# The end of a two-layer kernel: eight pieces, two DMA queues, and two of the eight sums on POOL

## The chip, the cores and the metric

The kernel runs on one NeuronCore of one Trainium2 chip. The metric is device time in microseconds. An engine is named as the profile names it: PE (TensorE), DVE (VectorE), ACT (ScalarE), POOL (GpSimd), SP (SyncE, which only issues DMAs here).

## The reference

The input x has 8 sequences of 256 tokens with 128 numbers each, in float32. Two layers follow each other:

```python
x = _L0_cond_ref(x, ...)   # adapter per sequence: down, gelu, expert matrix, up, residual, layer norm
# _L1_cond_ref: layer norm, norm over time, style affine -> h_flat, then a mixture of experts
gates, idx = jax.lax.top_k(probs, TOPK)                       # TOPK = 2 of E = 8 experts
gates = gates / gates.sum(-1, keepdims=True)
hid = jax.nn.relu(jnp.einsum('nd,edf->nef', h_flat, exp_w1) + exp_b1)
eout = jnp.einsum('nef,efd->ned', hid, exp_w2) + exp_b2
y = jnp.einsum('ned,ne->nd', eout, combine)
return x + y.reshape(x.shape)
```

So every one of the 2048 tokens ends as x plus two gated expert rows. The change is in the place where that last line is computed.

## The kernel before

The kernel is written by hand, engine by engine, with semaphores between them. The order of each engine's work is the order of its code. There are no pools and no planner.

The first part (to about 70 us) computes the adapter and the norms in four groups `g` of two sequences each (`G = 4`, `GB = 2`), and leaves the residual `x1` in SBUF, laid out `[128, G, 4, 128]`: partition p holds, for each sequence `c`, the `H = 2` tokens p*2 and p*2+1. It also sorts the tokens by expert: POOL scatters each token's row to HBM (`rows`) with indirect DMAs.

The second part works through 39 tiles (`TILES`) of 128 rows, one expert for each tile. SP fetches a tile's weights and rows, PE transposes the rows (L919), multiplies by the first matrix (L928) and the second (L941), DVE adds the bias (L760), ACT multiplies by the gate (L505) and writes `ysb`, and POOL scatters the 128 result rows to the HBM tensor `ys` with an indirect DMA (L382). `ys` holds 4096 rows: the two rows of a token lie beside each other, so a sequence is one piece of 256 KB. `sent[i]` counts the landed scatters out of buffer `i` of 12 (`NY`).

The end is what the change touches. SP waits until all scatters have landed (L317), and then issues four loads of `ys` into the SBUF tile `y` (L321), one for a group of two sequences. DVE waits for a group's load (`ld_y[g]`), adds the first of the two expert rows to `x1` (L776), waits for that with `sum_done`, and adds the second (L778). SP waits for each group (`out_done`) and stores it to the result (L324). All eight DMAs are on SP's queue, the four loads ahead of the four stores. `stored` ends the program. ACT and POOL have nothing to do after the last tile.

Of the kernel before, what the change touches and what calls it, by code (L numbers as in the profile page):

```python
# [18 lines left out]
ALU = mybir.AluOpType  # L19
# [26 lines left out]
def full_after(tokens):  # L46

    return -(-(2 * tokens - E * (P - 1)) // P)


STAGES = [(G // 2, 0, full_after(G // 2 * N)), (G - 1, full_after(G // 2 * N), full_after((G - 1) * N)),
          (G, full_after((G - 1) * N), TILES)]
ROW = D + 2
NW, NX, NY = 6, 12, 12
LN_EPS, T_EPS, SOFTPLUS_EPS = 1e-5, 1e-8, 1e-8
# [26 lines left out]
def program(nc, x_t, ids, adapt, style, route, wpack, w2, out, rows, ys):  # L82
    ctx = ExitStack()
    with ctx:
# [126 lines left out]
        act_t = [sb(f"act_{i}", [P, FC, P]) for i in range(2)]  # L211
        yb2 = [sb(f"yb2_{i}", [P, D]) for i in range(2)]
        ysb = [sb(f"ysb_{i}", [P, D]) for i in range(NY)]
        y = sb("y", [P, G, GB, H, 2, D])

        zb = [bank(f"zb{i}") for i in range(2)]
        yb = [bank(f"yb{i}") for i in range(2)]
# [55 lines left out]
        z_done, act_a, act_d = sem("z_done"), sem("act_a"), sem("act_d")  # L273
        y_done, yb2_done, ysb_done = sem("y_done"), sem("yb2_done"), sem("ysb_done")
        sent = [sem(f"sent{i}") for i in range(NY)]
        ld_y = [sem(f"ld_y{g}") for g in range(G)]
        sum_done, out_done, stored = sem("sum_done"), sem("out_done"), sem("stored")

        def need(eng, s, value):

            if value > 0:
                eng.wait_ge(s, value)

        block = ctx.enter_context(nc.Block())

        @block.sync
        def _(sp):
            sp.dma_start(ids_sb[:, :], ids).then_inc(ld_ids, 16)
            sp.dma_start(xT[:, 0, :], x_t[:, 0, :]).then_inc(ld_xt[0], 16)
            sp.dma_start(xT[:, 1:G, :], x_t[:, 1:G, :]).then_inc(ld_xt[1], 16)  # L290
            sp.dma_start(route_sb[:, :], route).then_inc(ld_route, 16)

            sp.wait_ge(blank_done, 2)
            sp.dma_start(rows[BLANK], blank[:, :]).then_inc(blanked, 16)

            def fetch(j):
                _, (which, expert) = nc.values_load_multi_w_load_instructions(
                    table[0:1, j, :], engines=[mybir.EngineType.SP], min_val=0, max_val=BLANK,
                    skip_runtime_bounds_check_because=IN_RANGE)
                expert = nc.s_assert_within(expert, 0, E - 1, skip_runtime_bounds_check_because=IN_RANGE)  # L300
                need(sp, yb2_done, j - NW + 1)
                sp.dma_start(wst[j % NW][:, :], wpack[bass.ds(expert, 1)].rearrange("o p c -> p (o c)")).then_inc(ld_w[j % NW], 16)
                need(sp, ysb_done, j - NX + 1)
                need(sp, sent[j % NX], 16 * (j // NX))
                sp.dma_start(xrow[j % NX][:, :], rows[bass.ds(which, 1)].rearrange("o p c -> p (o c)")).then_inc(ld_row[j % NX], 16)

            for n, (g, t0, t1) in enumerate(STAGES):
                sp.wait_ge(table_done, n + 1)
                for h in range(g):
                    sp.wait_ge(scattered[h], 16 * 2 * TI)  # L310
                if g == G:
                    sp.wait_ge(blanked, 16 * (E + 1))
                for j in range(t0, t1):
                    fetch(j)

            for i in range(NY):
                sp.wait_ge(sent[i], 16 * len(range(i, TILES, NY)))  # L317
            y_v = ys.rearrange("(g c p h k) d -> g p c (h k d)", g=G, c=GB, h=H, k=2)
            out_v = out.rearrange("(g c) (p h) d -> g p c (h d)", g=G, h=H)
            for g in range(G):  # L320
                sp.dma_start(y[:, g].rearrange("p c h k d -> p c (h k d)"), y_v[g]).then_inc(ld_y[g], 16)  # L321
            for g in range(G):
                sp.wait_ge(out_done, g + 1)
                sp.dma_start(out_v[g], x1[:, g].rearrange("p (c h) d -> p c (h d)", h=H)).then_inc(stored, 16)  # L324
            sp.wait_ge(stored, 16 * G)

        @block.gpsimd
        def _(pool):
            gp = nc.gpsimd
            linked = [0]  # L330

            def link(ins):

                linked[0] += 1
                ins.then_inc(pool_link, 1)
                pool.wait_ge(pool_link, linked[0])

            gp.memset(w_sel[:, :, :], 0.0).then_inc(zeros_done, 1)
            gp.memset(rest[:, :, :], 0.0).then_inc(zeros_done, 1)
            link(gp.memset(hid[:, :, :], 0.0))  # L340
            gp.memset(hid[A:A + 1, :, :], 1.0).then_inc(zeros_done, 1)
            pool.wait_ge(zeros_done, 3)
            gp.memset(hid[HALF + A:HALF + A + 1, :, :], 1.0).then_inc(zeros_done, 1)
            pool.wait_ge(zeros_done, 4)
            gp.memset(M2[:, :, :], 0.0).then_inc(zeros_done, 1)
            gp.memset(blank[:, :], 0.0).then_inc(blank_done, 1)
            pool.wait_ge(blank_done, 1)
            gp.memset(blank[:, D:D + 1].bitcast(I32), NOBODY).then_inc(blank_done, 1)
            gp.memset(ones_b[:, :], 1.0).then_inc(consts_done, 1)

            pool.wait_ge(ld_ids, 16)
            link(gp.tensor_copy(sub_f[:, :], ids_sb[0:NSUBJ, B:2 * B]))
            link(gp.tensor_scalar(sub_w[:, :], sub_f[:, :], 0.0, float(NSUBJ), ALU.is_lt, ALU.mult))
            link(gp.tensor_tensor(sub_w[:, :], sub_w[:, :], sub_f[:, :], ALU.add))
            link(gp.tensor_scalar(sub_w[:, :], sub_w[:, :], 0.0, float(NSUBJ - 1), ALU.max, ALU.min))
            pool.wait_ge(ld_adapt, 16)
            gp.tensor_scalar(oh_s[:, :], sub_w[:, :], pid[0:NSUBJ, :], None, ALU.is_equal).then_inc(subj_onehot, 1)
            gp.tensor_tensor(ln_g2[:, :], cols[:, COL_LN_G:COL_LN_G + 1], cols[:, COL_LN_G:COL_LN_G + 1], ALU.mult).then_inc(ln_g2_done, 1)
            pool.wait_ge(ld_route, 16)
            gp.tensor_copy(before_b[:, :], part(route_sb, ROUTE, "before")).then_inc(consts_done, 1)  # L360
            gp.tensor_copy(region_b[:, :, :], region[0:1, None, :].to_broadcast([1, TI + 1, E])).then_inc(consts_done, 1)
            gp.tensor_copy(packed_rows[:, :, :, D:D + 1].rearrange("p n k c -> p (n k) c").bitcast(I32),
                           dest[:, :, None].bitcast(I32)).then_inc(consts_done, 1)

            def scatter(g):
                pool.wait_ge(rows_done, g + 1)
                pool.wait_ge(gate_done, 2 * (g + 1))
                pool.wait_ge(slot_done, g + 1)
                for n in range(2 * TI):
                    i, k = g * TI + n // 2, n % 2  # L370
                    gp.indirect_dma_start(  # L371
                        out=rows.rearrange("q p c -> (q p) c"),
                        out_offset=bass.IndirectOffsetOnAxis(ap=slot[:, i, k:k + 1].bitcast(U32), axis=0),
                        in_=packed_rows[:, i, k, :], in_offset=None).then_inc(scattered[g], 16)

            pool.wait_ge(consts_done, 4)
            for g in range(G):
                scatter(g)
            for j in range(TILES):
                pool.wait_ge(ld_row[j % NX], 16 * (j // NX + 1))  # L380
                pool.wait_ge(ysb_done, j + 1)
                gp.indirect_dma_start(  # L382
                    out=ys[:, :], out_offset=bass.IndirectOffsetOnAxis(ap=xrow[j % NX][:, D:D + 1].bitcast(U32), axis=0),
                    in_=ysb[j % NY][:, :], in_offset=None,
                    bounds_check=2 * TOK - 1, oob_is_err=False).then_inc(sent[j % NY], 16)

        @block.scalar
        def _(act):
# [120 lines left out]
            for j in range(TILES):  # L509
                if j + 1 < TILES:  # L510
                    relu(j + 1)
                gated(j)
                if j < E:
                    begin = act.value_load(tail[0:1, j:j + 1], min_val=j * REGION, max_val=j * REGION + TOK)
                    act.dma_start(rows.rearrange("q p c -> (q p) c")[bass.ds(begin, P)], blank[:, :]).then_inc(blanked, 16)

        @block.vector
        def _(dve):
# [251 lines left out]
                    relu(j + 1)  # L770
                take_y(j)

            for g in range(G):
                dve.wait_ge(ld_y[g], 16)
                yk = [y[:, g, :, :, k, :].rearrange("p c h d -> p (c h) d") for k in range(2)]
                v.tensor_tensor(x1[:, g], x1[:, g], yk[0], ALU.add).then_inc(sum_done, 1)  # L776
                dve.wait_ge(sum_done, g + 1)
                v.tensor_tensor(x1[:, g], x1[:, g], yk[1], ALU.add).then_inc(out_done, 1)  # L778

        @block.tensor  # L780
        def _(pe):
# [257 lines left out]
```

## Time and profile before

| what | value |
|---|---|
| time, median of 3 runs | 182.76 us (180.28 to 187.0) |
| time of the profiled execution | 182.02 us |
| span of the profiled execution, first to last instruction | 179.9 us |
| outside the span in that execution | 2.1 us |
| PE, DVE, POOL, ACT busy | 65%, 54%, 43%, 37% of the span |
| granted TensorE clock, mean | 0.809 of full |
| last scatter of `ys` starts | 165.6 us |
| first load of `ys` issued | 167.8 us |
| last DVE sum ends | 177.3 us |

The span is one execution. The rows further down have times in microseconds from the start of the span, so the last 12 us of them are the end that the change rewrites. The program spends about 2.1 us outside the span, which the metric has in it too.

### The profile page before, as it was taken

How to read it: one execution, taken by the hardware profiler on the slowest of the kernel's cores; microseconds unless marked ns; L12 is line 12 of the kernel's file. 1: busy time of each engine (PE TensorE's matmuls, PEld its weight loads, DVE VectorE, ACT ScalarE, POOL GpSimd, SP SyncE). 2: the span in 40 equal slices, each digit the busy share in tenths (PEclk: the TensorE clock that was granted, in tenths of full speed). 3: DMA queues.
4: the chain of work that ended last, by engine and by line, in shares of the span. 5: the costliest groups of instructions: out<-in, count | busy, mean ns of one | idle time of the engine just before them, and what ended most of it. 6: DMA issues, size and time to landing. Idle time of an engine off the chain costs nothing.

```text
span 179.9 us, 3550 instructions
## 1 busy us (share of the span) xinstructions
PE 117.0 (65%) x886; PEld 104.4 (58%) x886; DVE 97.3 (54%) x440; ACT 67.3 (37%) x195; POOL 76.9 (43%) x93
## 2 busy tenths in 40 slices
PE   0399985226403626039399899999999999993000
PEld 0165764115203524029389799899899999993000
DVE  1752989986474674053045555546555555552074
ACT  2046364733716333002045454444445445452000
POOL 8610000027737647547444445544454554556000
PEclk9999999655555555556969999999999999999555
DMA  5803900001101149711168989989888889800495
GB/s 126 311 12 73 393 2 4 0 0 59 48 30 44 59 109 290 234 28 63 44 140 248 277 242 232 242 238 256 219 224 235 237 228 258 223 28 2 100 395 205
DMA packets 18002, 27.71 MB, mean 154 GB/s; under 512 B 2985, under 2 KB 10286, under 8 KB 17856
## 3 DMA queue, kind: packets, MB, share of 16 engines
q1 hardware_dynamic: 14128, 19.84, 40.1%
q0 software_dynamic: 2272, 4.24, 6.9%
q10 hardware_dynamic: 1584, 3.42, 5.7%
q8 instruction: 8, 0.13, 0.3%
q14 instruction: 10, 0.08, 0.1%
HBM read 21.60 MB, written 6.33 MB: 155 GB/s over the span
## 4 chain that ended last, share of the span: by engine, by line
PE 52%; DVE 21%; issue 8%; DMA 7%; another core or an unknown queue 6%; ACT 2%; POOL 1%; POOLq 0%; ACTq 0%; SPq 0%; DVEq 0%
PE yb L941 18%; PE zb L928 10%; PE bA L928 5%; PE bB L928 5%; DMA xT<-x_t 4%; PE yb L822 3%; DVE st L569 3%; PE tb L919 3%; DMA y<-ys 2%; PE bA L829 2%; DVE x L594 2%; DVE xg L587 2%; DVE st_t L604 2%; DVE x L778 2%
## 5 line engine op out<-in xcount | busy, mean ns | idle before, releaser
L382 POOL DMA_INDIRECT ys<-ysb,xrow x39 | 38.3, 983 | 40.1 <-issue 30.0
L371 POOL DMA_INDIRECT rows<-packed_rows,slot x32 | 31.1, 971 | 45.9 <-issue 36.5
L941 PE MATMUL yb<-w_sb,act 128*128 x312 | 42.1, 279 | 0.1
L941 PEld LDWEIGHTS yb<-w_sb,act 128*128 128x128 f32 x312 | 38.7, 195 | 0.3 <-issue 0.3
L499 ACT ACTIVATE act<-zb,wst 128x128 f32<-128x128 f32 x78 | 23.9, 356 | 18.7 <-PE zb L928 12.4
L505 ACT ACTIVATE ysb<-yb,xrow 128x128 f32<-128x128 f32 x39 | 15.7, 402 | 37.7 <-DVE yb L760 29.0
L928 PE MATMUL zb<-hT,wst 128*128 128x128 f32 x156 | 25.3, 286 | 4.2 <-issue 3.9
L928 PEld LDWEIGHTS zb<-hT,wst 128*128 128x128 f32 x156 | 21.5, 199 | 5.3 <-issue 5.3
L760 DVE TENSOR_TENSOR yb<-yb,wst 128x128 f32<-128x128 f32 x39 | 11.4, 291 | 16.6 <-issue 10.4
L754 DVE TENSOR_SCALAR act<-bA,wst 128x128 f32<-128x128 f32 x40 | 12.2, 347 | 12.7 <-PE bA L928 11.6
L754 DVE TENSOR_SCALAR act<-bB,wst 128x128 f32<-128x128 f32 x38 | 11.6, 347 | 11.1 <-PE bB L928 11.1
L928 PE MATMUL bA<-hT,wst 128*128 128x128 f32 x80 | 12.7, 282 | 0.0
L829 PE MATMUL bA<-style_sb,h 128*128 128x8 f32 x32 | 6.7, 337 | 8.9 <-ACT h L433 8.9
L928 PE MATMUL bB<-hT,wst 128*128 128x128 f32 x76 | 12.3, 287 | 0.0
L829 PEld LDWEIGHTS bA<-style_sb,h 128*128 128x128 f32 x32 | 6.3, 294 | 9.6 <-ACT h L433 9.6
L919 PE MATMUL tb<-adapt_sb,xrow 128*128 128x128 f32 x39 | 11.1, 291 | 0.8 <-issue 0.8
L747 DVE COPY hT<-tb 128x128 f32<-128x128 f32 x39 | 10.9, 282 | 0.9 <-issue 0.6
L928 PEld LDWEIGHTS bA<-hT,wst 128*128 128x128 f32 x80 | 11.0, 199 | 0.0
L928 PEld LDWEIGHTS bB<-hT,wst 128*128 128x128 f32 x76 | 10.8, 205 | 0.0
L822 PE MATMUL yb<-adapt_sb,hn 128*128 128x128 f32 x16 | 5.4, 419 | 6.2 <-ACT hn L417 3.6
L855 PE MATMUL bB<-used_b,before_b 128*128 128x1 bf16 x3 | 0.6, 185 | 12.3 <-DVE used_b L668 12.3
L822 PEld LDWEIGHTS yb<-adapt_sb,hn 128*128 128x128 f32 x16 | 2.9, 183 | 8.7 <-issue 7.1
(145 smaller groups left out, 154.2 us busy)
## 6 DMA issues: line engine op xcount, KB each, us to landing
wst<-wpack SPq DMA_DIRECT2D x39, 322.0 KB
xrow<-rows SPq DMA_DIRECT2D x39, 65.0 KB
w_sb<-w ACTq DMA_DIRECT2D x1, 2048.0 KB, 7.7
y<-ys SPq DMA_DIRECT2D x4, 512.0 KB, 5.3
result<-x SPq DMA_DIRECT2D x4, 256.0 KB, 2.3
xT<-x_t SPq DMA_DIRECT2D x1, 768.0 KB, 8.5
ys<-ysb,xrow POOLq DMA_INDIRECT x39
rows<-blank ACTq DMA_DIRECT2D x8, 65.0 KB
```

What stands on the lines that cost most here:

```text
L371: gp.indirect_dma_start(out=rows.rearrange("q p c -> (q p) c"), out_offset=bass.IndirectOffsetOnAxis(ap=slot[:, i, k:k + 1].bitcast(U32), ...
L382: gp.indirect_dma_start(out=ys[:, :], out_offset=bass.IndirectOffsetOnAxis(ap=xrow[j % NX][:, D:D + 1].bitcast(U32), axis=0), in_=ysb[j % ...
L499: sc.activation(act_t[j % 2][:, f, :], z_act[j % 2][:, f * P:(f + 1) * P], ACT.Relu, bias=b1[:, f:f + 1]).then_inc(act_a, 1)
L505: sc.activation(ysb[j % NY][:, :], yb2[j % 2][:, :], ACT.Copy, scale=xrow[j % NX][:, D + 1:D + 2]).then_inc(ysb_done, 1)
L747: v.tensor_copy(hT[j % 2][:, :], tb[j % 2][:, 0:P]).then_inc(hT_done, 1)
L754: v.tensor_scalar(act_t[j % 2][:, f, :], z_dve[j % 2][:, (f - 2) * P:(f - 1) * P], b1[:, f:f + 1], 0.0, ALU.add, ALU.max).then_inc(act_d, 1)
L760: v.tensor_tensor(yb2[j % 2][:, :], yb[j % 2][:, 0:D], wst[j % NW][:, WPACK["b2"][0]:WPACK["b2"][1]], ALU.add)\
L822: last = te.transpose(yb[g % 2][:, i * P:(i + 1) * P], hn[g % 2][:, i, :], ident)
L829: last = te.matmul(logit_ps(g)[:, i, :], h2[g % 2][:, i * P:(i + 1) * P], rw_sb, start=True, stop=True)
L919: te.transpose(tb[j % 2][:, 0:P], xrow[j % NX][:, 0:D], ident).then_inc(rowT_done, 1)
L928: mm = te.matmul(z, wst[j % NW][:, f * P:(f + 1) * P], hT[j % 2][:, :], start=True, stop=True)
L941: mm = te.matmul(yb[j % 2][:, 0:D], act_t[j % 2][:, f, :], mine[:, f, :], start=(f == 0), stop=(f == FC - 1))
```

## The change

The end is cut into eight pieces of one sequence each instead of four of two. A function `finish` runs on two queues: SP takes the pieces 0, 2, 4, 6 and ACT the pieces 1, 3, 5, 7, each with its loads and its stores. Both wait for all the scatters first. The sums of the pieces 2 and 5 (`POOL_SUMS`) go to POOL, the other six stay on DVE. Both queues wait at the end for all eight stores.

```diff
+POOL_SUMS = [2, 5]
...
-        y = sb("y", [P, G, GB, H, 2, D])
+        y = sb("y", [P, B, H, 2, D])
...
+        def finish(eng, first):
+
+            for i in range(NY):
+                eng.wait_ge(sent[i], 16 * len(range(i, TILES, NY)))
+            mine = range(first, B, 2)
+            for c in mine:
+                eng.dma_start(y[:, c].rearrange("p h k d -> p (h k d)"), ys.rearrange("(c p h k) d -> c p (h k d)", c=B, h=H, k=2)[c])\
+                   .then_inc(ld_y[c], 16)
+            for c in mine:
+                if c in POOL_SUMS:
+                    eng.wait_ge(out_p, POOL_SUMS.index(c) + 1)
+                else:
+                    eng.wait_ge(out_v, [d for d in range(B) if d not in POOL_SUMS].index(c) + 1)
+                eng.dma_start(out.rearrange("c (p h) d -> c p (h d)", h=H)[c], chunk(c).rearrange("p h d -> p (h d)")).then_inc(stored, 16)
+            eng.wait_ge(stored, 16 * B)
...
-            for i in range(NY):
-                sp.wait_ge(sent[i], 16 * len(range(i, TILES, NY)))
-            y_v = ys.rearrange("(g c p h k) d -> g p c (h k d)", g=G, c=GB, h=H, k=2)
-            out_v = out.rearrange("(g c) (p h) d -> g p c (h d)", g=G, h=H)
-            for g in range(G):
-                sp.dma_start(y[:, g].rearrange("p c h k d -> p c (h k d)"), y_v[g]).then_inc(ld_y[g], 16)
-            for g in range(G):
-                sp.wait_ge(out_done, g + 1)
-                sp.dma_start(out_v[g], x1[:, g].rearrange("p (c h) d -> p c (h d)", h=H)).then_inc(stored, 16)
-            sp.wait_ge(stored, 16 * G)
+            finish(sp, 0)
...
+            pool.wait_ge(x1_done, TI * G)
+            for n, c in enumerate(POOL_SUMS):
+                pool.wait_ge(ld_y[c], 16)
+                gp.tensor_tensor(chunk(c), chunk(c), y[:, c, :, 0, :], ALU.add).then_inc(sum_p, 1)
+                pool.wait_ge(sum_p, n + 1)
+                gp.tensor_tensor(chunk(c), chunk(c), y[:, c, :, 1, :], ALU.add).then_inc(out_p, 1)
...
+            finish(act, 1)
...
-            for g in range(G):
-                dve.wait_ge(ld_y[g], 16)
-                yk = [y[:, g, :, :, k, :].rearrange("p c h d -> p (c h) d") for k in range(2)]
-                v.tensor_tensor(x1[:, g], x1[:, g], yk[0], ALU.add).then_inc(sum_done, 1)
-                dve.wait_ge(sum_done, g + 1)
-                v.tensor_tensor(x1[:, g], x1[:, g], yk[1], ALU.add).then_inc(out_done, 1)
+            mine = [c for c in range(B) if c not in POOL_SUMS]
+            for n, c in enumerate(mine):
+                dve.wait_ge(ld_y[c], 16)
+                v.tensor_tensor(chunk(c), chunk(c), y[:, c, :, 0, :], ALU.add).then_inc(sum_v, 1)
+                dve.wait_ge(sum_v, n + 1)
+                v.tensor_tensor(chunk(c), chunk(c), y[:, c, :, 1, :], ALU.add).then_inc(out_v, 1)
```

How the instructions stand on the engines, at the end of the program. In these rows `x` is the tile `x1`, `y` is what was loaded, `yb_0` is a buffer of `yb2`, and `result` is the output. First DVE, before:

```order
L760 TENSOR_TENSOR yb_0<-yb,wst 128x128 [waits ysb_done,y_done]
L776 TENSOR_TENSOR x<-x,y 128x512 [waits ld_y0]
L778 TENSOR_TENSOR x<-x,y 128x512 [waits sum_done]
L776 TENSOR_TENSOR x<-x,y 128x512 [waits ld_y1]
L778 TENSOR_TENSOR x<-x,y 128x512 [waits sum_done]
```

DVE in the changed kernel, from the same place, to the end:

```order
L796 TENSOR_TENSOR x<-x,y 128x256 [waits ld_y0]
L798 TENSOR_TENSOR x<-x,y 128x256 [waits sum_v]
L796 TENSOR_TENSOR x<-x,y 128x256 [waits ld_y1]
L798 TENSOR_TENSOR x<-x,y 128x256 [waits sum_v]
L796 TENSOR_TENSOR x<-x,y 128x256 [waits ld_y3]
L798 TENSOR_TENSOR x<-x,y 128x256 [waits sum_v]
L796 TENSOR_TENSOR x<-x,y 128x256 [waits ld_y4]
L798 TENSOR_TENSOR x<-x,y 128x256 [waits sum_v]
L796 TENSOR_TENSOR x<-x,y 128x256 [waits ld_y6]
L798 TENSOR_TENSOR x<-x,y 128x256 [waits sum_v]
L796 TENSOR_TENSOR x<-x,y 128x256 [waits ld_y7]
L798 TENSOR_TENSOR x<-x,y 128x256 [waits sum_v]
```

DVE had eight sums of 512 columns and has twelve of 256. The pieces 2 and 5 are missing there, and stand on POOL behind its last scatter:

```order
L394 DMA ys<-ysb,xrow 4096x128 [waits ysb_done,ld_row2]
L401 TENSOR_TENSOR x<-x,y 128x256 [waits ld_y2,x1_done]
L403 TENSOR_TENSOR x<-x,y 128x256 [waits sum_p]
L401 TENSOR_TENSOR x<-x,y 128x256 [waits ld_y5]
L403 TENSOR_TENSOR x<-x,y 128x256 [waits sum_p]
L85 UNCONDITIONAL_BRANCH
```

POOL ended with the scatter before. ACT ended with its last tile's gate (L505 before, L523 now), and behind it there is now:

```order
L523 ACTIVATE ysb<-yb_0,xrow 128x128 [waits sent2,yb2_done]
L295 DMA y<-ys 128x512 [waits sent6,sent7,sent5,sent8,sent4,sent9,sent3,sent10,sent2,sent11,sent1,sent0]
L295 DMA y<-ys 128x512 x3
L302 DMA result<-x 128x256 [waits out_v] x2
L302 DMA result<-x 128x256 [waits out_p]
L302 DMA result<-x 128x256 [waits out_v]
L85 UNCONDITIONAL_BRANCH [waits stored]
```

The last store of ACT's queue, piece 7, stands behind the store of piece 5, which waits for POOL.

## Rows read from the trace of the kernel before

**Rows 1.** The page: span, and busy time of each engine.
```profile
span 179.9 us, 3550 instructions
...
PE 117.0 (65%) x886; PEld 104.4 (58%) x886; DVE 97.3 (54%) x440; ACT 67.3 (37%) x195; POOL 76.9 (43%) x93
```

**Rows 2.** The chain of waits, 160 to 180 us: start, us, what.
```profile
165.59 2.12 DMA ys<-ysb,xrow
...
167.83 3.99 DMA y<-ys
...
171.84 0.70 DVE x L776
...
172.57 0.69 DVE x L778
173.26 0.64 DVE x L776
...
176.61 0.69 DVE x L778
```

**Rows 3.** Stretches of the end: us, busy by engine, PEclk, DMA share, GB/s.
```profile
168.75:170.25 1.50, 0.00 (x0) 0.00 (x0) 0.00 (x0) 0.00 (x0) 0.00 (x0) 0.50 0.87 130
170.25:171.75 1.50, 0.00 (x0) 0.00 (x0) 0.00 (x0) 0.00 (x0) 0.00 (x0) 0.50 1.04 401
171.75:173.25 1.50, 0.00 (x0) 0.00 (x0) 1.37 (x3) 0.00 (x0) 0.00 (x0) 0.50 1.06 410
173.25:174.75 1.50, 0.00 (x0) 0.00 (x0) 1.47 (x4) 0.00 (x0) 0.00 (x0) 0.50 1.05 389
```

**Rows 4.** Instructions by tile, `y`: SP's loads, issue ns, first and last start, landing.
```profile
L321 SPq DMA_DIRECT2D y<-ys x4: 388/466/469, 167.8 to 169.3; - x4
...
DMA to landing us min/median/max: 4.0/5.3/6.6
```

**Rows 5.** Instructions by tile, `result`: SP's stores, and their landing.
```profile
L324 SPq DMA_DIRECT2D result<-x x4: 372/376/378, 173.3 to 177.3; - x4
...
DMA to landing us min/median/max: 2.1/2.3/3.2
```

**Rows 6.** Groups by line and shape, DVE: count, busy us, mean ns, idle before.
```profile
L760 DVE TENSOR_TENSOR yb<-yb,wst 128x128 f32<-128x128 f32 x39 | 11.4, 291 | 16.6 <-issue 10.4 <-remote 4.8 <-PE yb L941 1.4
...
L778 DVE TENSOR_TENSOR x<-x,y 128x512 f32<-128x512 f32 x4 | 2.8, 692 | 0.1
```

**Rows 7.** Line L515: the eight DMAs that ACT issues before, ns.
```profile
L515 ACTq DMA_DIRECT2D rows<-blank x8: 339/359/387, 90.8 to 105.9; - x8
```

**Rows 8.** Groups by line and shape, POOL.
```profile
L382 POOL DMA_INDIRECT ys<-ysb,xrow x39 | 38.3, 983 | 40.1 <-issue 30.0 <-ACT ysb L505 10.2
...
L345 POOL MEMSET M<- 128x1024 f32 x1 | 1.0, 956 | 0.1
...
L338 POOL MEMSET w_sel<- 128x512 f32 x1 | 0.5, 524 | 0.3 <-POOLq L1032 0.3
```

**Rows 9.** Order of time, 3 to 9 us, DVE and POOL beside each other.
```profile
3.66 0.98 DVE L529 CAST dom_f<-ids_sb 128x8 f32<-128x8 int32 x1 [3.66 <-DMA ids_sb<-ids]
3.66 0.95 POOL L343 MEMSET hid<- 1x1024 f32 x1
4.67 0.96 POOL L345 MEMSET M<- 128x1024 f32 x1
4.67 1.12 DVE L530 TENSOR_SCALAR dom_c<-dom_f 128x8 f32<-128x8 f32 x1
...
6.47 0.15 DVE L538 TENSOR_SCALAR inval<-valid 32x8 f32<-32x8 f32 x1
...
6.65 0.19 POOL L354 TENSOR_TENSOR sub_w<-sub_w,sub_f 32x8 f32<-32x8 f32 x1
...
6.66 0.47 DVE L542 TENSOR_TENSOR w_masked<-adapt_sb,m_e 128x256 f32<-128x256 f32 x1
...
7.50 0.40 DVE L547 TENSOR_TENSOR rest<-adapt_sb,inval 32x256 f32<-32x256 f32 x1
7.63 0.32 POOL L358 TENSOR_TENSOR ln_g<-adapt_sb 128x1 f32<-128x1 f32 x1
```

More of the change, by code:

```diff
@@ L275, in program @@
         sent = [sem(f"sent{i}") for i in range(NY)]
-        ld_y = [sem(f"ld_y{g}") for g in range(G)]
-        sum_done, out_done, stored = sem("sum_done"), sem("out_done"), sem("stored")
+        ld_y = [sem(f"ld_y{c}") for c in range(B)]
+        sum_v, out_v, sum_p, out_p, stored = sem("sum_v"), sem("out_v"), sem("sum_p"), sem("out_p"), sem("stored")
         def need(eng, s, value):
@@ L282, in need, with chunk @@
                 eng.wait_ge(s, value)
+        def chunk(c):
+            return x1[:, c // GB, c % GB * H:(c % GB + 1) * H, :]
+        def finish(eng, first):
[12 more added lines that the diff above has]
+            eng.wait_ge(stored, 16 * B)
         block = ctx.enter_context(nc.Block())
```

## The prediction

> **What bounds the end now.** Read the chain of waits first, because the busy shares say little here: PE is busy 65% of the span and DVE 54% [rows 1], but nothing of PE's work is in the last 12 us. The chain [rows 2] is one line of work. The last scatter of `ys` starts at 165.59 and has landed 2.12 us later. SP issues the first load at 167.83, and DVE can start 3.99 us later, at 171.84. From there DVE works without a hole: a sum starts at 171.84, the second of the same group at 172.57, the next group at 173.26, and the last sum runs from 176.61 to 177.30. The span ends at 179.9, 2.6 us after that, and 2.1 us of it is the last store [rows 5].
>
> Then read what the DMA engines do in that time. The stretches [rows 3] show 130 GB/s from 168.75 to 170.25, and about 400 GB/s with a DMA share over 1.0 in the three stretches behind it. So the DMA engines are full while DVE is full. The four loads land between 4.0 and 6.6 us after their issue [rows 4]: the first at 167.83 + 4.0 = 171.8, the last at 169.3 + 6.6 = 175.9. That is one group each (175.9 - 171.84) / 3 = 1.35 us, and a group costs DVE 173.26 - 171.84 = 1.42 us for the first and (177.30 - 173.26) / 3 = 1.35 us for each of the others. Loads and sums go at the same pace, and both bind. An end that starts earlier or goes finer gains only if both of them allow it.
>
> **The queues.** Nothing moves ahead of 167.8 us: the tile loop is the same, and the 12 waits of ACT for `sent` end with the same landing as SP's. ACT has nothing queued behind these waits but its own loads and stores, and nobody else waits for it. SP issued four loads of 512 KB at 0.47 us each [rows 4]; now each queue issues four of 256 KB, on ACT at 0.36 by its nearest row [rows 7]. The bytes are the same 2 MB of loads and 1 MB of stores through the same DMA engines, which are full already. So I take the rate as it is: 512 KB each 1.35 us. The two queues take turns, so pieces 0 and 1 land together when 512 KB have moved, at 171.84, where group 0 did; 2 and 3 at 173.2; 4 and 5 at 174.55; 6 and 7 at 175.9. That a piece is smaller brings nothing at the head, because its partner of the other queue goes beside it.
> By the Trainium skill, page "DMA: Bandwidth & Descriptors", section "Issuing engines are not separate DMA queues", DMAs of all queues interleave on the same DMA engines, and a second issuing engine saves only issue time. By that rule the sum has no term for the second queue either.
>
> **The price of a sum on DVE.** No row has 128x256 from two plain tiles. 512 columns take 692 ns and 128, with one input in PSUM, take 291 [rows 6], so a column costs (692 - 291) / 384 = 1.04 ns and 256 columns 291 + 128 x 1.04 = 425 ns. The two nearest sums of 256 columns took 0.40 and 0.47 us [rows 9], which are the bounds. Between the two sums of a piece the wait costs 0.04 us (172.57 - 171.84 - 0.69), and the next piece overlaps by as much as 0.06. So a piece is 2 x 0.43 - 0.02 = 0.84 us on DVE, against 0.675 for half of a group: the smaller size costs 0.16 us for each piece. Six pieces are 5.04 us, eight would be 6.7.
>
> **The price of a sum on POOL.** POOL has no large sum before. Its small one (32x8) took 0.19 us [rows 9], which is mostly fixed. A pass over 512 more columns costs 956 - 524 = 432 ns in the memsets [rows 8], 0.84 ns a column. One pass for 256 columns gives 0.19 + 0.22 = 0.41 us as the low end. Two passes, one for each input, give 0.62, three 0.83, the high end. I take 0.62, since the operation reads two tiles.
> The page "GPSIMD Engine Reference" of the Trainium skill, section "3.1 Elementwise — side-by-side cycle accounting", gives 4497 ns for such an add of 2048 columns. An estimate in proportion from that is 0.56 us, by which the sum below would be 0.2 us lower.
>
> **Both at once.** This is the term that decides. In the rows at the start [rows 9], DVE's cast of 8 columns takes 0.98 us and its next one 1.12, while others of 8 columns take 0.15. The first begins at 3.66 with POOL's memset of 0.95 us, the second at 4.67 with POOL's memset of 0.96, and each ends just after it. Two engines that shared nothing would not do that. With sums it goes the other way round at 7.63: POOL's one-column operation takes 0.32 us, against 0.19 for its sum of 8 columns, and ends 0.05 us after DVE's 256-column sum of two SBUF tiles has ended (7.90). Against it stands one case: at 6.65 POOL's sum of 8 columns starts a hundredth before DVE's, and both have their ordinary length. That is also what a first come, first served lock of the port would show. I forecast that DVE's and POOL's sums exclude each other.
> The Trainium skill, page "SBUF — State Buffer", section "Who interferes with whom", states this rule: "A DVE instruction with two SBUF inputs contends with a GpSimd instruction that reads SBUF", and whoever comes second waits for the whole instruction. By that rule the whole POOL sum counts, the upper of the two values below, 183.9 us.
>
> **The sum with exclusion.** From 171.84 on something is always ready: by 173.2 DVE has done not quite two pieces, and then POOL's first piece is there too. The work goes one behind the other: 6 x 0.84 + 4 x (0.62 + 0.04) = 7.68 us, so the last sum ends at 179.52, 2.22 later than 177.30. If POOL's fixed 0.19 lies outside the lock, as the 0.05 us at 7.95 suggests, it is 5.04 + 4 x 0.43 = 6.76, an end at 178.60, 1.30 later. The last store is now 128 KB and no longer 256: at 400 GB/s that is 0.33 us less. A last store queued behind POOL's piece costs 0.37 of issue [rows 5] at most, and is likely out of the way. The result is +1.9 or +0.97; I take the middle, +1.4. Against the 182.02 us of the profiled execution that is **183.4 us**. With the bounds of POOL's price: 0.41 with its fixed part outside gives 5.92 us and +0.1, 182.15; 0.83 wholly inside gives 8.52 and +2.7, 184.8. That execution lies 0.74 under the median of 182.76, and the runs go from 180.28 to 187.0. About 2% (3.65 us) is what this measurement can tell from no change.
>
> **Rivals.**
> - *No exclusion.* POOL's two pieces (1.3 us each) run beside DVE's and end before 176. DVE is then held by landings: 6 and 7 come together at 175.9, it needs 1.68 us for both and ends at 177.58, +0.28. With the store's -0.33 it is -0.05: 182.0 us. For it: the case at 6.65. Against: the casts.
> - *The queues do help.* From 168.75 to 170.25 only 130 GB/s moved, at 400 the same bytes take 0.5 us, so 1.0 us of the head is lost to something other than bandwidth, and two queues may have more in flight. And if one queue gets ahead, only one piece is left at 175.9: DVE ends at 176.74, -0.56, and with the store -0.9. Without exclusion that gives 181.1, with the whole head 180.1. Against: the first loads were issued within 2 us of each other on one queue and the DMA share in that stretch is already 0.87.
> - *Slower by over 2%.* A POOL sum is much dearer than its passes, and DVE waits for each. The place is pieces 2 and 5; the price that decides is 1.1 us for one: then the row of work is 5.04 + 4 x 1.1 = 9.5 us, +4.0 - 0.33. POOL's scatter (0.98) and its 1024-column memset (0.96) [rows 8] come near to it, but a 256-column sum would have to be 1.1 of them.
> - *The change doesn't do what it says.* The piece 7 is stored behind piece 5, which waits for POOL. If POOL's sums are late, taking work off DVE is worth nothing, and the end is POOL's: with each POOL sum waiting for one of DVE's, piece 5 is done last, with the ends of the forecast, and its chance is in that of the forecast.
>
> **Chances.** Exclusion 0.52 (182.2 to 184.8), no exclusion 0.28 (182.0), the queues help 0.13 (180.1 to 181.1), a dear POOL 0.07 (186 and more). The range is 180.8 to 186.0: it takes in all cases but the last and half of the third, and on both sides the scatter of a median of few runs. Faster by over 2% needs -3.65 us of a 12 us end, which no case gives; scatter alone leaves 0.04. Slower by over 2%: 0.07 for the dear POOL and 0.03 for scatter on top of exclusion, 0.10. Within 2%: 0.86.
>
> **What the profile of the changed kernel would show.** DVE's 256-column sums at 0.43 us where POOL is idle, and at 0.8 or more, or preceded by a hole, where POOL sums: that is exclusion, and if they stay at 0.43 it is refuted. POOL's sums at 0.4 to 0.8 us. The first two pieces landing together at 171.8 and the last two together at 175.9, or not. The last sum ending at 178.6 to 179.5. A chain of waits that goes through POOL's sums. The prediction is wrong if DVE's last sum ends before 177.3, or if the stretch at 168.75 moves over 200 GB/s.

## The result, and the profile after

The changed kernel is slower. The ratio of its time to that of the kernel before is 1.0152, with a 95% interval of 1.0084 to 1.022; whether it is slower by over 2% is left open by that. The runs that the ratio compares average 180.6 us before and 183.4 us now, so the change costs +2.8 us (1.5 to 4.0). Of the ten runs of each kernel, four before and six of the changed one were in a slower state, which the ratio leaves out; with them the medians are 181.54 and 187.9 us, and the profiled execution of the changed kernel (184.94 us) was in it too. A second profile of the same kernel, at the end of the experiments, has the same end.

The span of the profiled execution is 183.0 us. Part of the difference between two executions lies ahead of the end, in the tile loop, which is the same code: the first load of `ys` was issued at 168.18 here and at 167.83 before. So everything below counts from that first issue to the end of the span: **before 179.9 - 167.83 = 12.1 us, after 183.0 - 168.18 = 14.8 us, +2.75**. That is the ratio's 2.8 us, so the end is enough to explain the result.

The order of time at the end of the changed kernel (start, us, engine, line):

```profile
168.18 1.76 SPq L295 DMA_DIRECT2D y<-ys  x4
168.20 1.81 ACTq L295 DMA_DIRECT2D y<-ys  x4
172.01 0.43 DVE L796 TENSOR_TENSOR x<-x,y 128x256 f32<-128x256 f32 x1 [7.73 <-DMA y<-ys]
...
172.81 0.42 DVE L796 TENSOR_TENSOR x<-x,y 128x256 f32<-128x256 f32 x1
...
173.26 0.42 DVE L798 TENSOR_TENSOR x<-x,y 128x256 f32<-128x256 f32 x1
173.31 0.95 POOL L401 TENSOR_TENSOR x<-x,y 128x256 f32<-128x256 f32 x1 [6.40 <-DMA y<-ys]
173.62 0.93 DVE L796 TENSOR_TENSOR x<-x,y 128x256 f32<-128x256 f32 x1
...
174.35 0.78 POOL L403 TENSOR_TENSOR x<-x,y 128x256 f32<-128x256 f32 x1
174.58 0.83 DVE L798 TENSOR_TENSOR x<-x,y 128x256 f32<-128x256 f32 x1
175.27 0.72 POOL L401 TENSOR_TENSOR x<-x,y 128x256 f32<-128x256 f32 x1
175.34 0.94 DVE L796 TENSOR_TENSOR x<-x,y 128x256 f32<-128x256 f32 x1
176.07 0.78 POOL L403 TENSOR_TENSOR x<-x,y 128x256 f32<-128x256 f32 x1
176.31 0.83 DVE L798 TENSOR_TENSOR x<-x,y 128x256 f32<-128x256 f32 x1
...
178.30 0.42 DVE L798 TENSOR_TENSOR x<-x,y 128x256 f32<-128x256 f32 x1
```

See two things. Where POOL rests, a sum of DVE is 0.42 us and a piece 0.80 (172.01 to 172.81). The four sums of DVE that have a sum of POOL beside them are 0.83 to 0.94: POOL and DVE take turns, one sum each, and a turn of both (from the end of one POOL sum to the end of the next) takes 0.86 us. And DVE has no hole from 172.01 to 178.72, a line of 6.71 us. The last sum ends 10.54 us after the first issue, against 177.30 - 167.83 = 9.47 before: +1.07.

That leaves 2.75 - 1.07 = 1.7 us that is neither a load nor a sum. It lies behind the last sum: 183.0 - 178.72 = 4.3 us, against 179.9 - 177.30 = 2.6 before [rows 2]. What SP's queue waits for there, changed kernel (us in total, times, longest):

```profile
SPq L85 <- PEq L85: 2.3, 1, 2.3
SPq L85 <- DMA result<-x: 2.2, 1, 2.2
```

Before, the same view has these two rows:

```profile
SPq L84 <- DMA result<-x: 1.8, 1, 1.8
...
SPq L84 <- PEq L84: 0.2, 1, 0.2
```

After the last store has landed, SP waits 2.3 us more, at the barrier with which the block ends (L85, L84 before: the line that opens the program's context), and it waited 0.2 before. The name PEq doesn't say who came late: PE's own drain was over at 164.0, as the next rows show. Who came late stands in the instructions of that one line, on each engine's own queue (duration in ns, min/median/max, then first and last start in us):

```profile
L85 POOLq EVENT_SEMAPHORE  x2: 17/17/17, 182.8 to 182.9; - x2
L85 PEldq DRAIN  x1: 1000/1000/1000, 163.0 to 163.0; - x1
L85 POOLq DRAIN  x1: 6720/6720/6720, 176.0 to 176.0; - x1
L85 DVEq DRAIN  x1: 464/464/464, 178.3 to 178.3; - x1
...
L85 SPq DRAIN  x1: 7/7/7, 180.7 to 180.7; - x1
L85 ACTq DRAIN  x1: 8/8/8, 180.7 to 180.7; - x1
L85 SPq EVENT_SEMAPHORE  x1: 17/17/17, 182.9 to 182.9; - x1
```

Each engine ends with a drain, the instruction that stands behind its last work at the end of the block. SP and ACT reach theirs at 180.7, when all stores have landed. POOL's starts at 176.0, but takes 6.72 us, to 182.7; POOL signals at 182.8, SP at 182.9 (the EVENT_SEMAPHORE rows), and the span ends at 183.0. POOL's last sum ended at 176.07 + 0.78 = 176.85: **the drain is over 5.9 us behind it**. Before, it was the same 5.9 us, but they were hidden:

```profile
L84 POOLq DRAIN  x1: 7482/7482/7482, 165.0 to 165.0; - x1
```

POOL's last scatter ended at 165.59 + 0.98 = 166.57, the drain at 172.5, 5.9 us later and 7 us before the last store had landed (SP's drain at 179.7). In the changed kernel POOL's last work lies 10.3 us later in the program, and its drain became the last thing in it. Without the drain the end would be about 12.7 us (an estimate: SP's drain at 180.7, and 0.2 us for the barrier, from 168.18), 0.6 us more than before. The drain makes it 14.8.

What the chain of waits says here is worth a look, because it leads astray. For the changed kernel it ends so (start, us, what):

```profile
177.51 0.42 DVE x L798
177.93 0.35 DVE x L796
...
178.30 0.42 DVE x L798
```

It follows the sums and stops at the last one. Neither POOL nor a drain is in it, although the last 2.1 us before the barrier opens are POOL's.

The loads (instructions by tile `y`, as in rows 4):

```profile
L295 SPq DMA_DIRECT2D y<-ys x4: 332/430/433, 168.2 to 169.5; - x4
L295 ACTq DMA_DIRECT2D y<-ys x4: 358/454/455, 168.2 to 169.6; - x4
...
DMA to landing us min/median/max: 3.8/5.3/6.7
```

The first lands 3.8 us after its issue, and 4.0 before; 512 KB in two halves are nearly as late as in one.

### The profile page after: what moved, and what is told of

Read it like the earlier page. It is cut to its first block, busy times and chain, and to the rows that moved or that the text cites. A ratio compares the mean times of both kernels' runs of the same rounds, so it can differ in the third digit from the quotient of the medians.

```text
span 183.0 us, 3574 instructions
## 1 busy us (share of the span) xinstructions
PE 117.0 (64%) x886; PEld 104.5 (57%) x886; DVE 98.3 (54%) x444; ACT 67.4 (37%) x195; POOL 80.4 (44%) x97
## 4 chain that ended last, share of the span: by engine, by line
PE 46%; DVE 22%; DMA 10%; issue 9%; another core or an unknown queue 6%; SPq 3%; ACT 2%; POOL 1%; POOLq 0%; DVEq 0%
PE yb L961 14%; PE zb L948 9%; PE bA L948 4%; PE bB L948 4%; DMA xT<-x_t 3%; DMA xrow<-rows 3%; PE yb L842 3%; DVE st L589 3%; PE tb L939 2%; DMA y<-ys 2%; PE bA L849 2%; DVE x L798 2%; DVE x L614 2%; DVE x L796 2%
## 5 line engine op out<-in xcount | busy, mean ns | idle before, releaser
L523 ACT ACTIVATE ysb<-yb,xrow 128x128 f32<-128x128 f32 x39 | 15.7, 401 | 38.1 <-DVE yb L780 34.6
L774 DVE TENSOR_SCALAR act<-bA,wst 128x128 f32<-128x128 f32 x40 | 12.2, 345 | 12.8 <-PE bA L948 10.6
L948 PE MATMUL bA<-hT,wst 128*128 128x128 f32 x80 | 12.7, 282 | 0.0
L948 PE MATMUL bB<-hT,wst 128*128 128x128 f32 x76 | 12.2, 285 | 0.0
L875 PE MATMUL bB<-used_b,before_b 128*128 128x1 bf16 x3 | 0.6, 184 | 12.3 <-DVE used_b L688 12.3
```

Of the source, the lines that this page charges most:

```text
L523: sc.activation(ysb[j % NY][:, :], yb2[j % 2][:, :], ACT.Copy, scale=xrow[j % NX][:, D + 1:D + 2]).then_inc(ysb_done, 1)
L774: v.tensor_scalar(act_t[j % 2][:, f, :], z_dve[j % 2][:, (f - 2) * P:(f - 1) * P], b1[:, f:f + 1], 0.0, ALU.add, ALU.max).then_inc(act_d, 1)
L948: mm = te.matmul(z, wst[j % NW][:, f * P:(f + 1) * P], hT[j % 2][:, :], start=True, stop=True)
```

## The experiments

All ratios are to the kernel before, measured beside it on the same chip, with their 95% intervals in brackets. A time with a plus sign is the ratio turned into us. "End" is the time from the first load's issue to the end of the span in the profiled execution (12.1 us before, 14.8 changed).

**All eight sums on DVE.** Two queues and eight pieces stay, POOL does nothing:

```diff
-POOL_SUMS = [2, 5]
+POOL_SUMS = []
```

> The changed kernel with all eight pieces summed by DVE and POOL doing nothing behind its last scatter (POOL_SUMS empty). Theory of the drain (the program ends only when POOL's drain, some 5.9 us long, is over, and it starts from POOL's last sum): with POOL idle at the end the drain is over by about 173 and the last store ends the program. DVE needs 8 x 0.80 = 6.4 us from 172.0, so the last sum ends near 178.4, about where it does in the changed kernel (178.7), and the span ends 2.2 us later, 180.6 to 180.9: about +0.9 us against before, and some 2 us less than the changed kernel. Rival (exclusion alone costs the time, the end of the block is not POOL's): then this kernel gains only what the sums gain, 0.3 us, against the changed kernel, and stays at about +2.4.

Measured: 1.0036 (0.9996 to 1.0076), +0.65 us, which the interval doesn't tell from nothing; end 182.6 - 170.38 = 12.2 us. All 16 sums take 0.42 us (mean 424 and 418 ns), the last ends at 180.41, 10.0 us after the issue. The drain of POOL:

```profile
L85 POOLq DRAIN  x1: 7308/7308/7308, 167.7 to 167.7; - x1
```

It is over at 175.0, behind POOL's last scatter by the same 5.9 us (168.14 + 0.98 = 169.12), and SP's last wait for the barrier is 0.2 us again. So the sums on POOL cost most of the loss: 2.1 us of it by the ratios, 2.6 by the ends. The last sum of this kernel is only 0.5 us earlier than in the changed kernel, but its end is 2.6 us shorter: the other 2.1 us are the drain.

**The kernel before, with one small memset on POOL at the end.** Nothing else is changed:

```diff
+        late = sb("late", [P, 1])
...
+            pool.wait_ge(ld_y[G - 1], 16)
+            gp.memset(late[:, :], 0.0)
```

> The kernel before with one POOL instruction more: a memset of one column of an unused tile, behind a wait for the last load (about 175.9). It touches no port that matters and nobody waits for it. Theory of the drain: POOL's last instruction ends near 176.0 and no longer at 166.6, its drain ends 5.9 us later near 181.9, and the span becomes about 182.2, +2.3 us against before. Rival (the drain's length before was only the wait for the scatters' descriptors or for the barrier, and is short behind a memset): +0.0 us.

Measured: 1.0183 (1.0121 to 1.0246), +3.3 us (2.2 to 4.5); end 181.7 - 167.58 = 14.1 us, 2.0 more than before. A memset of 0.10 us for which nobody waits makes the kernel before about as slow as the changed one. It took no time from DVE: the last sum ends at 176.94, 9.4 us after the issue, as before. Order of time, and POOL's drain:

```profile
175.53 0.10 POOL L388 MEMSET late<- 128x1 f32 x1 [9.21 <-DMA y<-ys]
```

```profile
L84 POOLq DRAIN  x1: 5998/5998/5998, 175.5 to 175.5; - x1
```

The memset ends at 175.63, the drain at 181.5, 5.9 us later, and SP was through with its last store, and in its own drain, at 179.3. SP's wait for the barrier is 2.4 us, against 0.2 before: the trace has 2.2 us of drain. The ratio says 1.3 us more than the 2.0 of the end.

**The same memset early.** POOL waits for the first load:

```diff
-            pool.wait_ge(ld_y[G - 1], 16)
+            pool.wait_ge(ld_y[0], 16)
```

> As the kernel with the late memset, but POOL waits for the first load (171.8) and not for the last. The drain is over 5.9 us later, near 177.8, while the last store lands near 179.4, so it is covered: 0.0 us against before (the late one gave +3.3). Rival (any POOL instruction behind the scatters costs the end something, since it is the wake-up and not the drain): +1 or more.

Measured: 1.0067 (1.0018 to 1.0115); end 180.3 - 168.62 = 11.7 us. POOL's drain:

```profile
L84 POOLq DRAIN  x1: 5998/5998/5998, 172.3 to 172.3; - x1
```

It is over at 178.3, and SP's comes at 180.1: covered, and the end is no longer than before. The ratio is 1.2 us over 1 all the same (0.3 to 2.1), which is what the rival of this run expected. So the time doesn't refute that rival; only the trace speaks against it, since it has nothing of 1.2 us at the end. The late memset has such a rest too (1.3 us), and the difference of the two ratios, 2.1 us, is the size of the drain. Where the rest comes from stays open.

**POOL only writes.** In the changed kernel POOL's four sums become memsets of the same 256 columns, and the sums of pieces 2 and 5 are left out:

```diff
-                gp.tensor_tensor(chunk(c), chunk(c), y[:, c, :, 0, :], ALU.add).then_inc(sum_p, 1)
+                gp.memset(chunk(c), 0.0).then_inc(sum_p, 1)
```

> The changed kernel, but POOL writes zeros over its pieces 2 and 5 with memsets (same place, same waits) and reads nothing; the sums of these two pieces are left out. If exclusion is a matter of POOL's reads beside DVE's two inputs, every DVE sum is 0.42 to 0.43 us, none 0.8 or more, and the last sum ends near 177.3 to 177.6. If any POOL work on SBUF excludes DVE's sums, one DVE sum beside each memset is stretched by 0.2 to 0.3. In both cases the drain behind POOL's last memset (near 175.2) should set the end near 181.3, about +1.5 us against before; without the drain theory it would be near +0.1.

Measured: 1.0125 (1.0056 to 1.0195), +2.3 us; end 187.3 - 173.44 = 13.9 us. Order of time where POOL and DVE meet:

```profile
178.44 0.31 POOL L401 MEMSET x<- 128x256 f32 x1 [6.25 <-DMA y<-ys]
178.76 0.43 DVE L796 TENSOR_TENSOR x<-x,y 128x256 f32<-128x256 f32 x1
...
178.80 0.31 POOL L403 MEMSET x<- 128x256 f32 x1
179.22 0.42 DVE L798 TENSOR_TENSOR x<-x,y 128x256 f32<-128x256 f32 x1
```

DVE's sum and POOL's memset run in the same 0.3 us and neither is stretched. So it is POOL's reading that excludes DVE's sums of two SBUF tiles, not its writing. (DVE's cast and the operation behind it in rows 9 were stretched beside memsets; they are not sums of two tiles.) The rule that the prediction cited from the Trainium skill, page "SBUF — State Buffer", section "Who interferes with whom", says the same of POOL instructions that only write, and the trace agrees: 0.43 beside a memset, 0.83 to 0.94 beside a sum. The exclusion is gone, the drain isn't: POOL's last memset ends at 181.14, its drain at 187.0:

```profile
L85 POOLq DRAIN  x1: 6227/6227/6227, 180.8 to 180.8; - x1
```

SP's drain comes at 185.0, and most of the loss is still there: the end is 1.8 us longer than before, where I had expected +1.5. The last sum ends 9.6 us after the issue, as expected.

**POOL's sums alone.** DVE's sums are cut to one column; the other columns of its six pieces stay without their expert rows:

```diff
-                v.tensor_tensor(chunk(c), chunk(c), y[:, c, :, 0, :], ALU.add).then_inc(sum_v, 1)
+                v.tensor_tensor(chunk(c)[:, 0, 0:1], chunk(c)[:, 0, 0:1], y[:, c, 0, 0, 0:1], ALU.add).then_inc(sum_v, 1)
```

> The changed kernel with DVE's twelve sums cut to one column each, so that POOL's four sums of 256 columns run alone; the other columns of DVE's six pieces stay without their expert rows. In the changed kernel POOL's sums took 0.72 to 0.95 us beside DVE's, and DVE's took 0.83 to 0.94 instead of 0.42. Exclusion, with POOL holding the port for 0.44 us and waiting for DVE in the rest: alone each takes 0.55 to 0.6 us. If POOL's own length is the 0.78 us seen there, it stays at 0.78. The drain theory gives the end 5.9 us behind POOL's last sum in either case: POOL's sums end at 174.55 + 1.2 = 175.8 and the span is near 182.0.

Measured in a single execution: 185.77 us; end 183.8 - 168.97 = 14.8 us. Order of time:

```profile
174.17 0.72 POOL L401 TENSOR_TENSOR x<-x,y 128x256 f32<-128x256 f32 x1 [6.45 <-DMA y<-ys]
174.43 0.47 DVE L796 TENSOR_TENSOR x<-x,y 128x1 f32<-128x1 f32 x1 [0.99 <-DMA y<-ys]
...
176.97 0.72 POOL L403 TENSOR_TENSOR x<-x,y 128x256 f32<-128x256 f32 x1
177.01 0.70 DVE L798 TENSOR_TENSOR x<-x,y 128x1 f32<-128x1 f32 x1
```

POOL needs 0.72 us for 256 columns, not the 0.55 to 0.6 that I expected: both theories of this run had the size wrong. The exclusion shows in its purest form. A sum of one column, 0.16 us elsewhere, takes 0.47 and 0.70, and ends with POOL's (174.90 and 174.89; 177.71 and 177.69). And with the work of DVE nearly gone, the end is as long as in the changed kernel, because POOL's last sum ends at 177.69, 8.7 us after the issue, as there, and the drain 5.9 us later. I had expected both about 1 us earlier, but POOL waited 0.48 us for the load of its second piece.

**One sum on POOL, the first.**

```diff
-POOL_SUMS = [2, 5]
+POOL_SUMS = [0]
```

> The changed kernel with one piece on POOL, the first (POOL_SUMS = [0]), seven on DVE. Exclusion is kept, but POOL's last sum ends near 174, so its drain is over near 179.9, before the last store has landed. Line of work from 172.0: 7 x 0.80 + 2 x 0.44 = 6.5 us, the last sum at 178.5, the last store 2.2 later: about +0.8 us against before, near the kernel with all eight sums on DVE (+0.65). Rival (a POOL sum anywhere at the end costs about 1 us of drain each): +1.7 or more.

Measured: 1.000 (0.9934 to 1.0065); end 180.2 - 167.73 = 12.5 us. DVE's first two sums stand beside POOL's, and all others take 0.41 to 0.43 us:

```profile
171.57 0.81 DVE L796 TENSOR_TENSOR x<-x,y 128x256 f32<-128x256 f32 x1 [7.75 <-DMA y<-ys]
...
172.42 0.83 DVE L798 TENSOR_TENSOR x<-x,y 128x256 f32<-128x256 f32 x1
```

```profile
L85 POOLq DRAIN  x1: 6722/6722/6722, 172.1 to 172.1; - x1
```

The last sum ends at 178.02, 10.3 us after the issue. POOL's drain is over at 178.8, and SP's comes at 179.9. The exclusion is still paid, the drain not, and no difference to the kernel before can be measured; the expected +0.8 lies inside the interval too (-1.2 to +1.2 us), while the rival's +1.7 doesn't. So a POOL sum at the end doesn't cost a drain wherever it stands.

**Eight pieces on one queue.** All sums on DVE (`POOL_SUMS = []`), and:

```diff
-            mine = range(first, B, 2)
+            mine = range(first, B)
...
-            finish(act, 1)
```

> Eight pieces, all loads and stores on SP's queue, all sums on DVE. If turns between the two queues are what makes pieces land in pairs, the first piece now lands alone at about 171.2 and DVE starts 0.6 us earlier than before; DVE's eight pieces (6.4 us) then end at about 177.6, 0.3 later than the four groups, and the smaller last store gives 0.3 back: 0.0 us against before (-0.4 to +0.3), some 0.9 less than the same on two queues. Rival (pieces on one queue land no earlier, because the head of the loads is the same latency): the first sum at 171.8, the end +0.6.

Measured: 1.0015 (0.9958 to 1.0073); end 181.5 - 169.60 = 11.9 us. The first sum starts 2.66 us after the first issue (172.26 - 169.60), against 3.8 in the changed kernel. That fits two queues that take turns. It is not the whole account: with pieces of 1, 2, 2, 2, 1 sequences (below) the first piece has the same size and is alone on its queue too, and its sum started only after 3.4 us. DVE then waits 0.22 us for a load, the last sum ends 9.8 us after the issue, and the gain at the head is gone. No difference in the time can be measured.

**Four groups on two queues.** Only the queues of the change: groups 0 and 2 on SP, 1 and 3 on ACT. Against the kernel before:

```diff
-            for g in range(G):
+            for g in range(first, G, 2):
...
+            finish(act, 1)
```

> The kernel before with its four groups on two queues: 0 and 2 on SP, 1 and 3 on ACT, sums on DVE. If the queues share the DMA engines packet by packet, groups 0 and 1 land together when 1 MB has moved, about 5.0 us after the issue instead of 4.0, and 2 and 3 together at the end: DVE starts 1.0 to 1.3 us later and the last sum ends that much later. If a group of one queue lands undisturbed by the other's, the first sum starts 4.0 us after the issue as before.

Measured in a single execution: 182.37 us; end 180.2 - 167.41 = 12.8 us, 0.7 longer than before. The first sum starts 4.6 us after the issue and no longer 4.0. I had expected 5.0 to 5.3 from packet by packet turns; 4.6 is later than undisturbed, but less so.

**Pieces of 1, 2, 2, 2, 1 sequences.** One queue, DVE alone, to start early and end small:

```diff
+PIECES = [(0, 1), (1, 3), (3, 5), (5, 7), (7, 8)]
```

> A version meant to beat both: one queue, DVE alone, five pieces of 1, 2, 2, 2, 1 sequences. The first load lands 2.7 us after its issue and no longer 4.0 (the eight pieces on one queue showed 2.66), the last piece of one sequence needs 0.80 us behind the last landing and no longer 1.35, and its store is half as large. Loads bind: last landing 175.9 as before, last sum at 176.7 (0.6 earlier), the store's tail 2.2 instead of 2.6: -1.0 us against before, ratio 0.994 to 0.996. Rival (the load rate isn't kept with small pieces, as with eight on one queue, where landings came late): 0.0.

A miss. Measured: 1.0104 (1.0047 to 1.016), +1.9 us; end 182.8 - 169.34 = 13.5 us. The first sum starts after 3.4 us, not 2.7. Order of time:

```profile
174.02 0.69 DVE L779 TENSOR_TENSOR x<-x,y 128x512 f32<-128x512 f32 x1 [0.42 <-DMA y<-ys]
...
177.14 0.69 DVE L779 TENSOR_TENSOR x<-x,y 128x512 f32<-128x512 f32 x1 [1.70 <-DMA y<-ys]
```

DVE stands still for 1.70 us ahead of the third piece, and the loads took up to 7.9 us to land, where before none took over 6.6. One of SP's five issues took 831 ns, where the usual is 469. The kernel loses what it was to gain, and more. That the landings are late is shown; why, I didn't settle.

**Pairs summed together.** Eight loads and stores from two queues, but DVE sums two pieces at once, with 512 columns, and a store waits for its pair. Against the kernel with all eight sums on DVE (abridged):

```diff
-                dve.wait_ge(ld_y[c], 16)
-                v.tensor_tensor(chunk(c), chunk(c), y[:, c, :, 0, :], ALU.add).then_inc(sum_v, 1)
...
+                for c in range(g * GB, (g + 1) * GB):
+                    dve.wait_ge(ld_y[c], 16)
...
+                v.tensor_tensor(x1[:, g], x1[:, g], yk[0], ALU.add).then_inc(sum_v, 1)
```

> A version that puts together what helped: eight loads and eight stores from two queues (the first sum started 3.6 us after the issue and not 4.0; the last store is half as large), but DVE sums a pair of pieces at once, four times two sums of 512 columns as before, and POOL does nothing. The last pair lands about 7.8 us after the first issue, the two sums take 1.42, so the last sum ends 9.2 us after the first issue instead of 9.5, and the tail behind it is 2.2 instead of 2.6: -0.7 us against before, ratio about 0.996. Rival (the landings of the pairs are as late as those of the four groups and the two stores at the end take their turns): 0.0.

Measured: 1.0025 (0.9965 to 1.0085); end 178.0 - 165.73 = 12.3 us. The third pair was waited for, 0.47 us, and the last sum ended 9.8 us after the issue. No gain: of the versions tried, none beats the kernel before.

**The changed kernel again**, with no edit:

> The changed kernel once more, on the same chip as the other two of this call. Drain theory: the span ends 6.1 us behind POOL's last sum, not 2.2 us behind the last store's issue; +2.8 us against before. The theory of exclusion alone would give +1.1 for the later last sum and -0.4 for the store, +0.7.

Measured: 1.0231 (1.0141 to 1.032), +4.2 us (2.6 to 5.8); end 181.4 - 166.35 = 15.1 us, 3.0 more than before. POOL's last sum ends at 175.29, its drain (6718 ns from 174.5) at 181.2, 5.9 us later; SP and ACT drained at 178.8. The last sum ended 10.5 us after the issue, as in the first profile. The expected +2.8 lies in the interval, the +0.7 of exclusion alone doesn't.

## Why the prediction was right, and where it wasn't

The range and the direction held. The forecast was +1.4 us, the measured cost is +2.8, twice that, and it is made of two errors that worked against each other. What the forecast counted, the sums and the last store, came to about 0.6 us and not 1.4; a term of 2.1 us was missing. So that the range held is in part luck. That the runs compared average the very 183.4 us of the forecast is chance as well, since the forecast started from an execution of 182.02 us and these runs from 180.6; the median of all ten, 187.9, lies outside the range.

- **The step that failed: the last store as the end of the program.** The sum has it that the last store ends the program, and takes 0.33 us off because that store is smaller. The runs show POOL's drain in that place: +1.7 us behind the last sum, where I had -0.33. The store by itself did as forecast (from the last sum to SP's drain 2.0 us, and 2.4 before); the drain then adds 2.1. The cue was in the trace of before, in the barrier's line, and I read only the rows of the work. The two memset kernels show the term by itself, an end 2.0 us longer with the late one and unchanged with the early one; and none of my rivals had it. The rival "slower by over 2%" wanted a POOL sum of 1.1 us, and no sum was that long. Piece 5 was ready at 176.85, ahead of piece 7 at 178.72, so the order of the stores cost nothing.
- **Exclusion: right.** The stretched sums are there (0.83 to 0.94), they vanish where POOL only writes, and they come back for a one-column sum. A POOL sum lengthens DVE's line by (6.71 - 6 x 0.80) / 4 = 0.48 us, near the lower of my two values (0.43) and not the 0.66 of the upper one. So the one that comes second waits, but not for the whole sum: alone the two take 0.42 + 0.72 = 1.14 us, in turns 0.86.
- **What I read exclusion from: in part another case.** The two slow operations of DVE at 3.66 and 4.67 [rows 9] stood beside memsets of POOL, and a memset stretched no sum of two SBUF tiles (POOL only writes). Of the rows before, only the one at 7.63 is of the kind that decides here, and the forecast of exclusion was better than its main evidence.
- **The price of POOL's sum: low.** 0.72 us alone, against 0.62; it lies inside my bounds of 0.41 and 0.83. Beside DVE's sums it shows 0.72 to 0.95, some of that waiting.
- **The price of DVE's sum: right.** 0.42 against 0.43; a piece 0.80 against 0.84.
- **The last sum: under its range.** Forecast 1.30 to 2.22 later. Measured from the issue it is 1.07; the first sum started 0.18 earlier, so the line of sums itself is 1.25 longer. The forecast had 6.76 to 7.68 for that line, and it took 6.71.
- **The queues: right in effect.** Landings 3.8 to 6.7 us after the issue, against 4.0 to 6.6: a second queue moves nothing faster. The rival that expected up to 1.0 us at the head got 0.2. The stretch from 168.75 moved 86 GB/s, far from the 200 that would have refuted me. The landing in pairs held only roughly: in the kernel with POOL's sums alone, the sums of pieces 4 and 5 started 6.5 and 7.2 us after the issue, each straight behind its load.
- **"A chain of waits that goes through POOL's sums": wrong.** The chain stays on DVE, whose sums were the longer line, and shows neither POOL nor the drain.

## What to carry to other kernels

Before you give an engine work near the end of a program, look at what it does when it is through. Here POOL needed 5.9 us from its last instruction to the barrier, so POOL work that ends less than that before the last store has landed made the program longer by itself, even a memset of 0.10 us. All these kernels scatter with POOL ahead of it; what the drain takes in a program without scatters, no run shows. And two engines share less than their idle times promise: sums of two SBUF tiles on DVE and POOL went one after the other, so the two pieces given to POOL took 2 x 0.80 = 1.6 us off DVE's line and put 4 x 0.48 = 1.9 us back.

## What the runs showed that I had not expected

POOL's drain ends 5.9 us behind POOL's last instruction, whichever of these it is: a scatter (before), a sum (changed, 176.85 to 182.7), a memset of 256 columns (181.14 to 187.0) or one of a single column (175.63 to 181.5). DVE's drain in the changed kernel is 0.46 us long and ends at 178.76, only 0.04 us behind its last sum. And the profile's chain of waits ends at the last work instruction: to see who holds the end of a program, read the drains of the barrier's line beside it.
